# A selective-scan kernel: projections moved in three engines' orders, and tile 0's state sum split between DMA and matmuls in another way

## The diff under test

- TensorE: `x_proj(0)` goes from the middle of unit 2 to behind it, the four pieces of `out_proj` come one place or one unit earlier (units 2 and 3 in place of 3 and 4), and `dt_proj` goes from behind unit 3 to behind unit 4. `n_sum(0)` goes from the middle of unit 12 to behind unit 11.
- VectorE: `softplus_sum` goes from ahead of unit 5 into unit 4, between its scans and the product that frees the unit for GpSimd; `residual` comes one unit earlier.
- GpSimd: tile 0 has no DMA of eighths any more; its `n_sum` adds four states with four matmuls.
- ScalarE: the exponentials of the next chunk's tile 0 are cut into 2, 3 and 3 states in place of 4 and 4, the first two ahead of `ut_copy(0)`.

```diff
-LEFT = 2
+LEFT = (4, 2, 2, 2)
...
# ScalarE
+                     ("front", exps(0, 0, 2)),
                      ("front", ut_copy(0)),
-                     ("front", exps(0, 0, 4)),
+                     ("front", exps(0, 2, 5)),
                      ("front", ut_copy(1)),
-                     ("front", exps(0, 4, 8)),
+                     ("front", exps(0, 5, 8)),
...
# TensorE, n_sum
-                    pe.wait_ge(s["eighths_added"], 16 * (ET * g + et + 1))
-                    for n in range(LEFT):
+                    if et == 0:
+                        pe.wait_ge(s["quarters_added"], 16 * (ET * g + 1))
+                    else:
+                        pe.wait_ge(s["eighths_added"], 16 * ((ET - 1) * g + et))
+                    for n in range(LEFT[et]):
...
# TensorE, amid
-                    (2, "front", x_proj(0)),
-                    (3, "late", out_proj(0, 0)),
+                    (2, "late", out_proj(0, 0)),
+                    (3, "late", out_proj(1, 0)),
...
-                    (10, "pre", conv(3, 0)),
-                    (12, "own", n_sum(0))]
+                    (10, "pre", conv(3, 0))]
...
# TensorE, items
+                     (2, "late", out_proj(0, 1)),
+                     (2, "front", x_proj(0)),
                      (2, "front", x_proj(1)),
                      (2, "pre", x_transpose),
-                     (3, "late", out_proj(0, 1)),
-                     (3, "front", dt_proj),
-                     (4, "late", out_proj(1, 0)),
-                     (4, "late", out_proj(1, 1)),
+                     (3, "late", out_proj(1, 1)),
+                     (4, "front", dt_proj),
...
+                     (11, "own", n_sum(0)),
                      (11, "front", u_block(0)),
...
# VectorE, scan_unit, behind the two scans
+                if u == 4 and there("front", c):
+                    softplus_sum(g + 1, c + 1)
...
# VectorE, items
-                     (5, "front", softplus_sum),
-                     (6, "late", residual),
+                     (5, "late", residual),
...
# GpSimd, items
                      (7, "own", add_quarters(0)),
-                     (9, "own", add_eighths(0)),
```

More of the change, by code:

```diff
@@ L840, in f @@
                     pe.wait_ge(s["seeded"], ET * g + et + 1)
-                    pe.wait_ge(s["eighths_added"], 16 * (ET * g + et + 1))
-                    for n in range(LEFT):
+                    if et == 0:
[3 more added lines that the diff above has]
+                    for n in range(LEFT[et]):
                         mm = pe.matmul(pY[:, 0:TC], ident[:], da[et][:, :, n, :], start=False,
-                                       stop=(n == LEFT - 1), skip_group_check=True)
+                                       stop=(n == LEFT[et] - 1), skip_group_check=True)
                     mm.then_inc(s["nsum_done"], 1)
@@ L1152, in f @@
                     pool.wait_ge(s["quarters_added"], 16 * (ET * g + et + 1))
-                    if c or et:
-                        pool.wait_ge(s["eighths_added"], 16 * (ET * g + et))
+                    if c or et > 1:
+                        pool.wait_ge(s["eighths_added"], 16 * ((ET - 1) * g + et - 1))
                     take_waits(pool, s["waited_pool"])
```

## The computation

```python
xz = einsum("bld,ed->ble", x, in_w);  xb, z = split(xz, 2)      # 512 channels each
xb = silu(conv4(xb) + cb)
delta, Bm, Cm = split(einsum("ble,re->blr", xb, xp_w))          # 16, 16, 16
delta = softplus(einsum("blr,er->ble", delta, dtw) + dtb)
dA = exp(delta[..., None] * -exp(a_log));  mi = delta * Bm * xb
v = 0.6 * v + mi;  h = dA_t * h + v                             # scan over time
y = (sum over 16 states of h * C_t + dp * xb) * silu(z)
x = x + einsum("ble,de->bld", y, ow)
```

## The kernel as it stood

| what | value |
|---|---|
| median of three runs | 2687.19 us (2679.94 to 2692.67) |
| profiled execution | 2684.61 us, its span 2682.7 us |
| busy share: PE, DVE, ACT, POOL | 84%, 73%, 66%, 72% |
| idle of DVE ahead of L1018, put down to `pv` of L815 | 325.0 us of the span |
| the first `v` of a chunk and of the next one, PE's timeline | 1205.48 and 1271.46 us |
| window 1200 to 1270 us: busy PE, DVE, ACT, POOL | 64.03, 57.57, 55.56, 55.64 us |
| the same window: granted clock of PE, share of DMA | 0.95, 0.86 |
| issue to landing of the DMAs of halves, quarters, eighths (medians) | 8.7, 5.5, 6.9 us |
| ACT, from its first read of the step projection (L526) to the end of L529 | 1225.16 to 1228.32 us |

### Its profile

The page is one execution under the profiler, slowest core; times in us unless marked ns, Lnnn a source line. Parts: engine busy times, 40 slices in busy tenths (PEclk is TensorE's granted clock), DMA queues, the critical chain, the costliest instruction groups (busy, mean ns, idle before and its releaser), DMA issues. The chain is left out here.

```text
span 2682.7 us, 35595 instructions
## 1 busy us (share of the span) xinstructions
PE 2252.3 (84%) x10344; PEld 1276.9 (48%) x10344; DVE 1949.2 (73%) x3026; ACT 1778.6 (66%) x3962; POOL 1919.0 (72%) x1039
## 2 busy tenths in 40 slices
PE   6889889988999888889889899998998774449994
PEld 4444444444444444444444444444444334326662
DVE  1778888888888888888878788888887873562222
ACT  5777777777777778777777777777787742212223
POOL 0678788888888888788777788887887880017773
PEclk7989999999999999899999999999999876559997
DMA  4488888888888888888888888888888897304556
GB/s 138 79 148 146 148 156 157 151 158 152 160 161 148 151 163 164 154 155 155 151 151 145 152 150 158 150 157 150 150 154 147 156 158 218 119 16 97 105 101 155
DMA packets 294127, 388.04 MB, mean 145 GB/s; under 512 B 16800, under 2 KB 206496, under 8 KB 293984
## 3 DMA queue, kind: packets, MB, share of 16 engines
q0 software_dynamic: 215120, 255.89, 61.9%
q1 hardware_dynamic: 77344, 130.65, 14.6%
q10 hardware_dynamic: 1584, 0.54, 0.1%
HBM read 122.26 MB, written 34.08 MB: 58 GB/s over the span
## 5 line engine op out<-in xcount | busy, mean ns | idle before, releaser
L1125 POOL TENSOR_TENSOR da<-da,cb 128x1024 f32<-128x1024 f32 x512 | 1363.1, 2662 | 336.6 <-DVE first L1029 306.3
L1024 DVE TENSOR_TENSOR_SCAN da<-da,pv 128x512 f32<-128x512 f32 x1024 | 1193.9, 1207 | 17.6
L577 ACT ACTIVATE da<-dl,rate 128x256 f32<-128x256 f32 x2048 | 857.2, 495 | 197.6 <-PE pY L843 191.4
L815 PE MATMUL pv<-mv,ut 64*128 64x256 f32 x4096 | 759.3, 449 | 52.7 <-DVE da L1024 42.5
L815 PEld LDWEIGHTS pv<-mv,ut 64*128 64x128 f32 x4096 | 326.5, 195 | 506.4 <-issue 267.8
L1018 DVE TENSOR_TENSOR pv<-pv,first 128x16 f32<-128x16 f32 x512 | 91.0, 178 | 334.2 <-PE pv L815 325.0
L689 PE MATMUL pp<-xnT,w_in 128*128 128x256 f32 x1024 | 296.8, 415 | 1.9 <-ACT xnT L453 1.9
L720 PE MATMUL pp<-xb,wdiag 128*128 128x256 f32 x1024 | 277.6, 400 | 0.0
L843 PE MATMUL pY<-da,ident 128*128 128x256 f32 x512 | 184.1, 494 | 104.9 <-DMA da<-da 104.8
L1156 POOL DMA_DIRECT2D da<-da x128 | 189.0, 1476 | 55.5 <-DMA da<-da 54.5
L689 PEld LDWEIGHTS pp<-xnT,w_in 128*128 128x128 f32 x1024 | 179.8, 195 | 102.4 <-issue 83.9
(11 more groups left out here) (163 smaller groups left out, 2715.6 us busy)
## 6 DMA issues: line engine op xcount, KB each, us to landing
da<-da POOLq DMA_DIRECT2D x128, 1024.0 KB, 8.7
cb<-c_rows SPq DMA_DIRECT2D x128, 512.0 KB, 5.8
da<-da POOLq DMA_DIRECT2D x128, 512.0 KB, 5.5
da<-da POOLq DMA_DIRECT2D x128, 256.0 KB, 6.9
xo<-seq SPq DMA_DIRECT2D x32, 256.0 KB, 2.7
seq<-xo SPq DMA_DIRECT2D x32, 256.0 KB, 2.2
w<-in_w SPq DMA_DIRECT2D x16, 512.0 KB, 5.2
x_in<-seq SPq DMA_DIRECT2D x31, 256.0 KB, 2.7
```

Source lines behind the costliest of these rows:

```text
L577: ins_ = act.activation(da[et][:, :, n, :], dl[q][:, et, :].rearrange("p (b t) -> p b t", b=NB), ACT.Exp, scale=rate[c // NC][:, et, n:n + 1])
L815: return pe.matmul(pv[u % 2][:, to, k * HT:(k + 1) * HT], ut[q][b][rows, et * P:(et + 1) * P], mv[q][b][rows, to, 0:HT], start=True, stop= ...
L1024: dve.tensor_tensor_scan(a[:, to], a[:, to], v[:, to], 0.0, ALU.mult, ALU.add).then_inc(s["scan_done"], 1)
L1125: pool.tensor_tensor(h, h, cb[:, b, :], ALU.mult).then_inc(s["p_done"], 1)
```

## A guess before measuring

The prediction took TensorE to hold the pace up to unit 4 and VectorE from unit 5 on. Of 4.5 us per chunk at best it kept 3 us, for 31 chunks 93 us: 2594 us, between 2535 and 2665.

## Measured

New time over old: 0.9743, so faster.

The kernel with the change takes 2619.57 us (median; 2612.96 to 2622.82), against 2689.10 us for the kernel before in the same set of runs: a ratio of 0.9743, 95% interval 0.9711 to 0.9776, 2.6% faster. The prediction was 2594 us, 2535 to 2665.

A forecast was written before the change was run, and what follows sets the result against it.

The forecast's parts named there:

- The chain: Units 4 to 5: operation lengths added up from tile 2's sum, putting unit 5 at about 1231.2 us instead of 1235.8.
- tile 2's, which the prediction watched: Unit 4: tile 2's eighths landing 4 to 5 us late would give 2730 us; slower by over 0.5%: chance 0.07.

## Looking back

### Why the prediction was right, and where it was not

The time fell inside the range, and the main cause is the change that was forecast to bring it, the new places in the orders. With them alone, and tile 0's sum as before, the kernel took 2583.26 us against 2677.95 us, a ratio of 0.9655, which is 92 to 95 us; the prediction had put 3 us by 31 chunks, 93 us, on them. The measured 0.9743 is this gain less what the other half of the change costs. That the size came out so well is in part luck: of the 3.57 us per chunk that the new places brought in the profiled execution, 1.93 us are in units 0 to 4, where the prediction saw all of it, and 1.28 us in units 11 to 15, where it saw none.

- *TensorE waits ahead of `x_proj` and `dt_proj`, falls to half speed behind these waits and so brings unit 4 late.* Right. After the change neither waits in most chunks (over the whole run some 10 us ahead of both together, in place of some 98 us), tile 2's sum takes 1.13 us in place of 2.07, and VectorE stands 0.62 us ahead of unit 4 in place of 5.86 us, though it stands 2.61 us ahead of unit 3 in the mean where it stood 0.73 us. The projections moved alone gave 2625.79 us against 2678.65, 0.9800 (0.9751 to 0.9848). The chunk that the prediction read was one of the slow ones: the mean idle time ahead of unit 4 was 4.50 us, and in 9 of 26 chunks the clock stayed at 1.00 from tile 1's sum to unit 5. At that clock the way from tile 1's sum to unit 5 took 24.43 us before and 22.44 us with the new places alone, so that 2.0 us of the gain there are the order itself and the rest is the clock.
- *`softplus_sum` takes 1.2 us where GpSimd has nothing to multiply.* Right: 3141 ns in the mean before, 1225 ns after. That addition moved alone gave 2632.37 us, 0.9833 (0.9788 to 0.9877). In the whole change most of it is lost again, since unit 4 comes early and VectorE then waits 1.72 us per chunk for ScalarE; with the addition put back ahead of unit 5 the kernel took 2633.78 us (0.9845). The Trainium skill ("SBUF — State Buffer", "Who interferes with whom") states that a VectorE instruction with two SBUF inputs contends with a GpSimd instruction that reads SBUF, and that the ports which they share are locked for one of them at a time. The trace agrees: the product starts at 1232.40 us before and lasts 2.34 us, and the addition starts at 1232.57 us and ends at 1235.83 us, 1.09 us after the product.
- *Unit 5 starts 4.5 us earlier at best, 3 us are kept, since DMAs that land late eat the rest.* The size was right, the place of the loss was not named. The chain has a small slip: 1226.5 us for `dt_proj` and 3.2 us for ScalarE make 1229.7 us and not 1229.3, which leaves some 4.2 us at best. The DMA that eats is that of tile 1's eighths, not of tile 2's, which the prediction watched (its sum waits 0.14 us in the mean). Tile 1's sum stands between the first units of a chunk and waits for a DMA that is issued behind unit 12 of the chunk before; its wait grew from 0.44 us to 1.40 us with the new places alone. From that sum to unit 5 it took 22.85 us with them in place of 25.60, 2.75 us less, of which the later start of the sum gave 0.8 us back.
- *From unit 5 on VectorE sets the pace as before.* Wrong in units 11 to 15. In the kernel before, TensorE's clock fell behind the wait ahead of tile 0's sum in 23 of 26 chunks, and these units took 18.15 us there and 16.09 us in the other three. With the new places alone it fell in 5 chunks, and the units took 16.63 us in the mean in place of 17.91.
- *At tile 0's sum a wait of 1.98 us goes and two matmuls come, in a stretch where VectorE has work, "so I count nothing for it".* This is the step that failed, in both ways. The stretch was not free: units 11 to 15 got 1.7 us shorter with tile 0's part alone (two DMA levels, four matmuls behind unit 11 and the new cut of the exponentials, nothing else), and the granted clock from tile 0's sum to the chunk's end rose from 0.88 to 1.00. And yet that kernel was slower: 2707.32 us against 2677.95, 1.0111 (1.0079 to 1.0142). A chunk that begins earlier only waits longer at tile 1's sum, whose DMA does not come earlier: 2.59 us in place of 0.44. So the half speed moved with the wait, from the end of a chunk to its start: from tile 1's sum to unit 5 the granted clock was 0.90 in place of 0.95, and the way took 1.2 us longer (26.79 us against 25.60), though at a clock of 1.00 it takes the same in both kernels (24.30 and 24.43 us). The sum starts 1.3 us later, the way is 1.2 us longer, units 11 to 15 are 1.7 us shorter: 0.8 us more per chunk. With the new places in, where `x_proj` and `dt_proj` no longer wait, the same part made that way 1.1 us longer (22.85 to 23.98), its clock fell in 23 of 26 chunks in place of 4, and tile 1's DMA took 9.87 us to land in place of 9.01.
- That the wait at tile 1's sum is what the change ran into is shown by taking its reason away: with tile 1 summed from four states too, so that it waits for the quarters alone, the wait was 0, the granted clock stayed at 1.00 in 25 of 26 chunks, and the kernel took 2520.80 us, 0.9414, where the change has 0.9743. That kernel also issues one DMA less per chunk, which was not priced by itself.

What stays open is in part why tile 1's DMA of eighths lands later. It lands behind that of tile 2's halves, 1 MB, which GpSimd issues some 3 us ahead of it. With tile 0's part alone it took 9.38 us in place of 8.84, and it was issued 0.47 us closer behind the halves (3.27 us in place of 3.74), which is most of it. With the whole change it landed 4.1 us behind the halves, against 3.4 us with the new places alone, although less data moves; no run took that apart. Nor does one show why the wait at tile 0's sum gets shorter with the new places.

### What to carry to other kernels

In a pipeline whose stages feed one another across rounds, look for the ring: what an engine's first wait of a round was issued by, and in which unit of the round before. Shortening a stretch that is not on the ring moves its idle time to the wait that closes it, and what that wait does to the clock behind it comes on top. Count over many rounds how often the clock falls behind a wait before a price is put on the wait: one round of the timeline misled here. Run the parts of a change apart, since here one half gave 0.9655 and the other 1.0111. An addition of two on-chip operands was best put where GpSimd was bound to wait for its result anyway (3.1 us became 1.2 us), as long as its own inputs are there by then.

### What the runs showed of the hardware that was not expected

- Removing work made the kernel slower: 32 DMAs of 256 KB fewer and no wait at tile 0's sum, at the price of 64 matmuls, gave 1.0111, by way of one longer wait and TensorE's half speed behind it.
- TensorE's clock fell to 1.2 GHz behind single waits for a DMA: after one of 2.80 us (granted clock 0.50 from 1181.20 to 1183.20 us, while the first operation behind the wait still took its 1.10 us) and after one of 4.45 us, where the first one already took 2.04 us. Behind the mean wait of 1.98 us ahead of tile 0's sum it was below 1.00 in 23 of 26 chunks. In the kernel before it also fell behind two waits of 1.26 and 1.76 us with some 6.6 us of work between them (0.53 from 1224.2 to 1231.5 us). With no wait ahead of tile 1's sum it was 1.00 over the 8.3 us shown.
- A DMA of eighths, 256 KB, took 4.4 us to land where it was issued in unit 4 or 5 (with `softplus_sum` alone moved) and 9.3 us in unit 13 of the same kernel, behind one of halves, 1 MB, issued some 3.3 us earlier.
